# Perceiver block on one core: the last pair's MLP in two halves of 512 columns

## The chip, the cores and the metric

The kernel runs on one core of one Trainium2 chip. The metric is the time of one execution on the device in microseconds (us); lower is better. Engines are called TensorE (PE in the rows; PEld is its weight load), VectorE (DVE), ScalarE (ACT), GpSimd (POOL) and SyncE (SP, which issues the DMAs).

## What is computed

x is 32 batches of 64 rows of 256 numbers. It goes through three steps, each added to its input: an attention over 1601 context rows and the 64 rows themselves, a causal latent attention with 16 heads, and a quantised gated MLP. Only the end of the MLP matters here:

```python
def _quant_act(x):
    s = jnp.max(jnp.abs(x), axis=-1, keepdims=True) / 127.0 + EPS
    xq = jnp.clip(jnp.round(x / s), -128.0, 127.0)
    return (xq, s)

def _qlinear(x, w):
    wq, ws = _quant_weight(w)
    xq, xs = _quant_act(x)
    y = jnp.einsum('bsi,oi->bso', xq, wq)
    return y * xs * ws

gate = jax.nn.silu(_qlinear(x, w_gate))
up = _qlinear(x, w_up)
return _qlinear(gate * up, w_down)      # gate, up: 1024 wide; result: 256 wide
...
x = x + _L0_ffn_ref(_layernorm(x, axis=-1), L0_ffn_w_gate, L0_ffn_w_up, L0_ffn_w_down)
```

The scale of the down projection needs the maximum over all 1024 columns of `gate * up`, so nothing of the rounding can start before the whole row is known.

## The kernel before

Two batches make a pair of 128 rows, which fill the 128 partitions; there are 16 pairs, 0 to 15. Each pair passes through a chain of small stages on all engines, and several pairs are under way at once, so that one pair's MLP runs beside another's attention. Every stage is a function of the pair, and each engine has its order of stages written out by hand; semaphores join them. The hand-written order ends with pair 15 alone, when no other pair is left to fill the gaps.

The stages at the end of a pair, in order, with the lines that the rows show:

- `hidden_max` (L1035) and `hidden_scale` (L1043 to L1047), VectorE: the maximum of `hidden` (128 x 1024), and the factor `qh`.
- `round_hidden` (L1305), ScalarE: one ACTIVATE over 1024 columns, multiplies by `qh` and rounds by adding a large number.
- `quantise_hidden` (L1052), VectorE: one TENSOR_SCALAR over 1024 columns, clips and writes `hq` in bf16.
- `turn_hq` (L704), TensorE: eight transposes of 128 x 128 into PSUM bank 3.
- `copy_hq_t` (L1310), ScalarE: one copy of 1024 bf16 columns, PSUM to `hq_t`.
- `down` (L715), TensorE: eight matmuls of 256 columns, summed in PSUM bank 2.
- `scale_down_out` (L1318), ScalarE: PSUM bank 2 times `sd`, to `y_sb`. Then `mlp_add` (L1510), GpSimd: adds `x2`. Then `store` (L302), SyncE: the DMA of 128 KB to `out`.

`down_scale` (L1505), GpSimd, makes `sd` from the same factor and stands ahead of `mlp_add(14)` in GpSimd's order. Of the stages named in the prediction, `round_xn3` (L1284), `clip_xq` (L1003) and `copy_xq_t` (L1289) are the same three operations on 256 columns; `gate_tanh` (L1294, L1300) is ScalarE on 512 columns; `latent_add` (L984) and `gated0` (L1008) are VectorE operations with an operand in PSUM; `norm` (L1424) is GpSimd on 256 columns.

Of the kernel before, what the change touches and what calls it, by code (L numbers as in the profile page):

```python
# [5 lines left out]
ALU = mybir.AluOpType  # L6
ACT = mybir.ActivationFunctionType
AX = mybir.AxisListType
F32 = mybir.dt.float32
BF16 = mybir.dt.bfloat16  # L10

P = 128
HALF = 64
QUARTER = 32
D = 256
# [5 lines left out]
IC = INNER // P  # L21
BANK = 512
# [7 lines left out]
QMAX = 127.0  # L30
MAGIC = 1.5 * 2.0 ** 23
# [6 lines left out]
def perceiver_kernel(nc, x, ctx_new, ctx_old, ctx_rows, ctx_tail, ctx_last, consts, wq, wk, wv, wo,  # L38
# [3 lines left out]
    out_pair = out.rearrange("(n p) d -> n p d", p=P)  # L42

    with ExitStack() as ctx:
        def sb(name, shape, dt=F32):
            return ctx.enter_context(nc.sbuf_tensor(name, shape, dt))
# [13 lines left out]
        w_down_q = sb("w_down_q", [P, IC, D], BF16)  # L60
# [6 lines left out]
        ident16 = sb("ident16", [P, P], BF16)  # L67
# [38 lines left out]
        x2 = [sb(f"x2{n}", [P, D]) for n in range(2)]  # L106
# [4 lines left out]
        gate_tanh, hidden = sb("gate_tanh", [P, 2, BANK]), sb("hidden", [P, 2, BANK])  # L111
        hq = sb("hq", [P, INNER], BF16)
        hq_t = sb("hq_t", [P, IC, P], BF16)
        y_sb = [sb(f"y_sb{n}", [P, D]) for n in range(2)]
# [12 lines left out]
        def bank(n):  # L127
            return PS[:, n * BANK:(n + 1) * BANK]
# [19 lines left out]
        def latent_out(first):  # L148
# [23 lines left out]
            "wscale2_made", "wrounded01", "wrounded2", "wquant01_made", "wquant2_made", "zeros_made",  # L172
            "consts_made", "stats_made1", "stats_made2", "stats_made3", "var_made1", "var_made2",
            "var_made3", "xmax_made", "xs_made", "hs_made", "rhs_made", "wscale_made",
            "wrecip_made", "ch_made", "wclipped", "plast_made", "den1_made", "blocks_cleared",
        )}

        def due(p, each=1):

            return each * (min(p, pairs - 1) + 1)  # L180

        def due_half(p, each):

            return each * (p // 2 + 1)
# [15 lines left out]
        def _(sp):  # L200
# [84 lines left out]
            @each_pair  # L285
            def load_last(p):
                if p >= 1:
                    sp.wait_ge(s["last_part_made"], due(p - 1))
                for b in range(2):
                    sp.dma_start(last_sb[HALF * b:HALF * b + HALF, :],  # L290
                                 ctx_last[2 * p + b].partition_broadcast(HALF)).then_inc(s["last_in"], 16)

            @each_pair
            def load_x_res(p):
                if p >= 1:
                    sp.wait_ge(s["x1_made"], due(p - 1))
                sp.dma_start(x_res[:], x_pair[p]).then_inc(s["x_res_in"], 16)

            @each_pair
            def store(p):  # L300
                sp.wait_ge(s["y_made"], due(p))
                sp.dma_start(out_pair[p], y_sb[p % 2][:]).then_inc(s[f"y_out{p % 2}"], 16)  # L302
# [40 lines left out]
            load_last(14); load_rows2(14); load_mixed(15); store(9)  # L343
            load_x_res(14); load_rows1(15); load_rows2(15); store(10)
            load_last(15); load_x_res(15); store(11); store(12)
            store(13); store(14); store(15)
            for n in range(2):
                sp.wait_ge(s[f"y_out{n}"], 16 * pairs // 2)

# [1 line left out]
        def _(pe):  # L351
# [313 lines left out]
            @each_pair  # L665
            def up_0(p):
                if p < 11:
                    pe.wait_ge(s["k2_t_made"], due(p + 2))
                if p >= 12:
                    pe.wait_ge(s["k2_t_made"], due(p + 2))  # L670
                pe.wait_ge(s["gated1"], due(p))
                mlp_in(bank(5), w_up_q, 0, "up_mm0")
# [16 lines left out]
            @each_pair  # L689
            def up_1(p):  # L690
                if p >= 9:
                    pe.wait_ge(s["v_made"], due(p + 5))
                pe.wait_ge(s["xq_t_made"], due(p))
                mlp_in(bank(1), w_up_q, 1, "up_mm1")

            @each_pair
            def turn_hq(p):
                if p >= 12:
                    pe.wait_ge(s["v_heads_made"], due(p + 3))
                pe.wait_ge(s["exp_done"], due(p + 5))  # L700
                pe.wait_ge(s["hq_made"], due(p))
                t16 = bank(3)[:].bitcast(BF16)
                for c in range(IC):
                    mm = pe.transpose(t16[:, c * P:(c + 1) * P], hq[:, c * P:(c + 1) * P], ident16[:])  # L704
                mm.then_inc(s["hq_t_mm"], 1)

            @each_pair
            def down(p):
                pe.wait_ge(s["hq_t_made"], due(p))
                if p < 9:  # L710
                    pe.wait_ge(s["xq_t_made"], due(p + 1))
                if p == 0:
                    pe.wait_ge(s["wquant2_made"], 1)
                for c in range(IC):
                    mm = pe.matmul(bank(2)[:, 0:D], hq_t[:, c, :], w_down_q[:, c, :], start=(c == 0), stop=(c == IC - 1))  # L715
                mm.then_inc(s["down_mm"], 1)
# [114 lines left out]
            gate_1(14); gate_0(14); latent_out(15); up_0(14)  # L831
            up_1(14); turn_xq(15); gate_0(15); gate_1(15)
            up_1(15); turn_hq(14); up_0(15); down(14)
            turn_hq(15); down(15)

        @block.vector
        def _(dve):
# [173 lines left out]
            @each_pair  # L1011
            def times_up0(p):
                dve.wait_ge(s["gated0"], due(p))
                dve.wait_ge(s["up_mm0"], due(p))
                dve.tensor_tensor(hidden[:, 0, :], hidden[:, 0, :], bank(5), ALU.mult).then_inc(s["hidden_made0"], 1)
# [9 lines left out]
            @each_pair  # L1025
            def times_up1(p):
                dve.wait_ge(s["gated1"], due(p))
                dve.wait_ge(s["up_mm1"], due(p))
                dve.tensor_tensor(hidden[:, 1, :], hidden[:, 1, :], bank(1), ALU.mult).then_inc(s["hidden_made1"], 1)

            @each_pair
            def hidden_max(p):
                dve.wait_ge(s["hidden_made0"], due(p))
                dve.wait_ge(s["hidden_made1"], due(p))
                dve.tensor_reduce(hmax[:], hidden[:], AX.XY, ALU.max, apply_absolute_value=True).then_inc(s["hmax_made"], 1)  # L1035

            @each_pair
            def hidden_scale(p):
# [7 lines left out]
                dve.wait_ge(s["rhs_made"], due(p))  # L1046
                dve.tensor_scalar(qh[:], rhs_[:], ch[:], None, ALU.mult).then_inc(s["qh_made"], 1)  # L1047

            @each_pair
            def quantise_hidden(p):  # L1050
                dve.wait_ge(s["h_rounded"], due(p))
                dve.tensor_scalar(hq[:].rearrange("p (n c) -> p n c", n=2), hidden[:], MAGIC, QMAX,  # L1052
                                  ALU.subtract, ALU.min).then_inc(s["hq_made"], 1)

            @each_pair
            def scale_gate_up(p):
# [136 lines left out]
            times_up0(14); scale_xn3(15); hidden_max(14); clip_xq(15)  # L1193
            hidden_scale(14); quantise_hidden(14); gated1(15); gated0(15)
            times_up1(15); times_up0(15); hidden_max(15); hidden_scale(15)
            quantise_hidden(15)

        @block.scalar
        def _(act):
# [81 lines left out]
            @each_pair  # L1281
            def round_xn3(p):
                act.wait_ge(s["rxs_made"], due(p))
                act.activation(xn3[:], xn3[:], ACT.Copy, scale=rxs[:], bias=MAGIC).then_inc(s["xq_rounded"], 1)  # L1284

            @each_pair
            def copy_xq_t(p):
                act.wait_ge(s["xq_t_mm"], due(p))
                act.copy(xq_t[:], bank(2)[:, 0:P].bitcast(BF16)).then_inc(s["xq_t_made"], 1)  # L1289

            @each_pair
            def gate_tanh0(p):
                act.wait_ge(s["gate_mm0"], due(p))
                act.activation(gate_tanh[:, 0, :], bank(4), ACT.Tanh, scale=cg[:]).then_inc(s["tanh_made0"], 1)  # L1294
# [7 lines left out]
            @each_pair  # L1302
            def round_hidden(p):
                act.wait_ge(s["qh_made"], due(p))
                act.activation(hidden[:], hidden[:], ACT.Copy, scale=qh[:], bias=MAGIC).then_inc(s["h_rounded"], 1)  # L1305

            @each_pair
            def copy_hq_t(p):
                act.wait_ge(s["hq_t_mm"], due(p))
                act.copy(hq_t[:], bank(3).bitcast(BF16)).then_inc(s["hq_t_made"], 1)  # L1310

            @each_pair
            def scale_down_out(p):
                act.wait_ge(s["down_mm"], due(p))
                if p >= 2:
                    act.wait_ge(s[f"y_out{p % 2}"], due_half(p - 2, 16))
                act.wait_ge(s["sd_made"], due(p))
                act.activation(y_sb[p % 2][:], bank(2)[:, 0:D], ACT.Copy, scale=sd[:]).then_inc(s["y_scaled"], 1)  # L1318
# [91 lines left out]
            copy_hq_t(13); latent_exp1(15); latent_exp0(15); scale_down_out(13)  # L1410
            round_xn3(14); copy_xq_t(14); gate_tanh1(14); gate_tanh0(14)
            round_xn3(15); copy_xq_t(15); round_hidden(14); gate_tanh1(15)
            gate_tanh0(15); copy_hq_t(14); scale_down_out(14); round_hidden(15)
            copy_hq_t(15); scale_down_out(15)

        @block.gpsimd
        def _(pool):
# [89 lines left out]
            @each_pair  # L1507
            def mlp_add(p):
                pool.wait_ge(s["y_scaled"], due(p))
                pool.tensor_tensor(y_sb[p % 2][:], y_sb[p % 2][:], x2[p % 2][:], ALU.add).then_inc(s["y_made"], 1)  # L1510
# [73 lines left out]
            root3(14); norm3(14); gate_scale(14); hidden_factor(14)  # L1584
            mlp_add(13); root3(15); norm3(15); gate_scale(15)
            hidden_factor(15); down_scale(14); down_scale(15); mlp_add(14)
            mlp_add(15)


# [71 lines left out]
```

## Time and profile before

| | |
|---|---|
| median of 3 runs | 482.77 us (480.44 to 483.62) |
| the profiled execution, its own time | 479.63 us |
| its span, first to last instruction | 477.2 us |
| time around the span | 2.43 us |
| mean granted TensorE clock | 0.975 |
| busy: PE, DVE, ACT, POOL | 429.8, 315.1, 196.9, 192.5 us |

Start times are counted from the start of the span. A granted clock of 1.00 is TensorE's 2.4 GHz, 0.50 is 1.2 GHz. TensorE's busy share falls to a half in the last few of its 40 slices of the span: there the kernel is a chain of single operations.

### The profile page before, as it was taken

What the parts mean: (1) busy time and instruction counts of PE and PEld (TensorE: products, weight loads), DVE (VectorE), ACT (ScalarE), POOL (GpSimd) and SP (SyncE); (2) the same over time, 40 slices, a digit from 0 to 9 for tenths busy, and PEclk for the clock granted to TensorE, in tenths of its full rate; (3) what the DMA queues carried; (4) which work ended last, traced back from release to release, by engine and by line L of the source; (5) the groups of instructions that cost most, each with busy time, mean ns of one, the idle gap of its engine ahead of it and who ended that gap; (6) DMA issues with size and microseconds to landing.
All of it is one profiled execution on the core that took longest, in us unless ns stands there. A gap on an engine that the chain in (4) does not pass through costs nothing.

```text
span 477.2 us, 15018 instructions
## 1 busy us (share of the span) xinstructions
PE 429.8 (90%) x6308; PEld 277.1 (58%) x6308; DVE 315.1 (66%) x635; ACT 196.9 (41%) x475; POOL 192.5 (40%) x300
## 2 busy tenths in 40 slices
PE   3578899999998999999999999998999999987752
PEld 3245474747575675748575757566575756665421
DVE  0323356567787667777777865776667788888862
ACT  2242140526262534435261625245352636355532
POOL 2102355152636344354344354234713452745321
PEclk9979999999999999999999999999999999998887
DMA  8999999998499795959599999897593532100000
GB/s 283 408 402 340 365 377 335 402 335 264 164 327 379 265 335 198 350 193 346 195 378 341 303 370 344 297 302 274 189 342 126 191 120 91 35 14 1 25 0 22
DMA packets 49297, 119.63 MB, mean 251 GB/s; under 512 B 4560, under 2 KB 31696, under 8 KB 48848
## 3 DMA queue, kind: packets, MB, share of 16 engines
q1 hardware_dynamic: 49232, 118.69, 70.8%
q8 instruction: 50, 0.82, 0.7%
q14 instruction: 15, 0.12, 0.1%
HBM read 116.57 MB, written 2.10 MB: 249 GB/s over the span
## 4 chain that ended last, share of the span: by engine, by line
PE 76%; SPq 9%; DMA 4%; issue 4%; DVE 3%; POOL 1%; ACT 1%; POOLq 0%; DVEq 0%; ACTq 0%
PE PS L389 19%; PE PS L379 16%; PE PS L366 8%; PE PS L372 8%; PE PS L395 5%; SPq L211 4%; PE PS L590 3%; PE PS L626 3%; DMA mixed_sb<-in_ctx_tail 2%; PE PS L715 2%; PE PS L360 2%; PE PS L631 2%; PE PS L534 2%; DMA out<-y_sb 1%; PE PS L560 1%
## 5 line engine op out<-in xcount | busy, mean ns | idle before, releaser
L379 PE MATMUL PS<-ctx_t_sb,q_t 128*32 128x417 f32 x1024 | 96.1, 515 | 6.7 <-issue 3.0
L194 POOL TENSOR_TENSOR k_heads<-k_t,consts_sb 128x512 f32<-128x512 f32 x32 | 34.2, 1080 | 91.9 <-ACT k_t L1263 91.9
L1236 ACT ACTIVATE prob<-PS,minus_max 128x417 f32<-128x417 f32 x64 | 38.0, 607 | 77.7 <-DVE minus_max L873 77.7
L379 PEld LDWEIGHTS PS<-ctx_t_sb,q_t 128*32 128x32 f32 x1024 | 33.0, 109 | 59.9 <-issue 58.0
L389 PE MATMUL PS<-rows_sb,prob_t 128*64 128x256 f32 x512 | 60.6, 383 | 0.2 <-issue 0.2
L1419 POOL TENSOR_SCALAR var_eps<-mean_var 128x1 f32<-128x1 f32 x48 | 10.6, 220 | 106.2 <-DVE mean_var L841 106.2
L389 PEld LDWEIGHTS PS<-rows_sb,prob_t 128*64 128x64 f32 x512 | 35.4, 137 | 19.0 <-issue 3.1
L1305 ACT ACTIVATE hidden<-hidden,numbers 128x1024 f32<-128x1024 f32 x16 | 18.4, 1149 | 57.0 <-DVE numbers L1047 57.0
L1424 POOL TENSOR_SCALAR xn<-x,mean_var,rstd 128x256 f32<-128x256 f32 x32 | 40.1, 1254 | 2.2
L845 DVE STREAM_TRANSPOSE prob_t<-prob 128x1024 f32<-128x1024 f32 (+1 forms) x32 | 32.9, 1035 | 3.6 <-ACT prob L1236 2.5
L972 DVE RECIPROCAL o_t<-PS 128x256 f32<-128x256 f32 x16 | 28.1, 1756 | 10.7 <-PE PS L631 10.1
L1421 POOL TENSOR_TENSOR rstd<-var_eps,minus_half 128x1 f32<-128x1 f32 x48 | 30.5, 635 | 4.0
L389 PE MATMUL PS<-rows_end_sb,prob_t 128*64 128x256 f32 x256 | 31.1, 385 | 0.0
L867 DVE TENSOR_REDUCE max<-PS 128x2 f32<-128x834 f32 x16 | 16.4, 1026 | 16.7 <-PE PS L379 16.7
L389 PEld LDWEIGHTS PS<-rows_end_sb,prob_t 128*64 128x64 f32 x256 | 17.0, 136 | 13.7 <-issue 6.5
L366 PE MATMUL PS<-xn_t,wk_sb 128*128 128x128 f32 x128 | 19.4, 299 | 2.9 <-ACT xn_t L1210 2.9
L395 PE MATMUL PS<-w_up_q,xq_t 128*128 128x512 bf16 x64 | 19.6, 395 | 1.4 <-issue 0.9
L366 PEld LDWEIGHTS PS<-xn_t,wk_sb 128*128 128x128 f32 x128 | 17.7, 208 | 5.5 <-ACT xn_t L1210 4.0
L715 PE MATMUL PS<-w_down_q,hq_t 128*128 128x256 bf16 x128 | 18.4, 292 | 2.3 <-ACT hq_t L1310 2.3
L395 PE MATMUL PS<-w_gate_q,xq_t 128*128 128x512 bf16 x64 | 19.6, 407 | 0.9 <-ACT xq_t L1289 0.9
L1424 POOL TENSOR_SCALAR xn<-x_ln,mean_var,rstd 128x256 f32<-128x256 f32 x16 | 19.8, 1237 | 1.4
L861 DVE TENSOR_REDUCE max<-PS 128x2 f32<-128x834 f32 x16 | 16.3, 1017 | 6.1 <-PE PS L379 6.1
(134 smaller groups left out, 889.7 us busy)
## 6 DMA issues: line engine op xcount, KB each, us to landing
rows_sb<-in_ctx_rows SPq DMA_DIRECT2D x64, 512.0 KB, 8.3
ctx_t_sb<-in_ctx_old SPq DMA_DIRECT2D x32, 834.0 KB, 9.9
ctx_t_sb<-in_ctx_new SPq DMA_DIRECT2D x32, 770.0 KB, 11.3
rows_end_sb<-in_ctx_rows SPq DMA_DIRECT2D x32, 512.0 KB, 6.5
x_ln<-in_x SPq DMA_DIRECT2D x16, 128.0 KB, 11.0
last_sb<-in_ctx_last SPq DMA_DIRECT2D x32, 64.0 KB, 9.3
mixed_sb<-in_ctx_tail SPq DMA_DIRECT2D x32, 64.0 KB, 6.0
x_res<-in_x SPq DMA_DIRECT2D x16, 128.0 KB, 7.7
```

The lines of the kernel that those rows point to most:

```text
L194: return eng.tensor_tensor(dst, src.rearrange("p (b k) -> p b k", b=2).unsqueeze(2).to_broadcast([P, 2, GH, HALF]), head_rows.unsqueeze(1) ...
L366: mm = pe.matmul(dst[:, e * P:(e + 1) * P], w[:, d, e * P:(e + 1) * P], src_t[:, d, :], start=(d == 0), stop=(d == DC - 1))
L372: mm = pe.matmul(dst, src_t[:, d, :], w[:, d, :], start=(d == 0), stop=(d == DC - 1))
L379: mm = pe.matmul(bank(i)[quarter(g), 0:SLOTS], q_t[:, d, quarter(i)], ctx_t_sb[p % 2][b][:, g, d, :], start=(d == 0), stop=(d == DC - 1))
L389: mm = pe.matmul(dst[half(b), 0:D], prob_t[:, c, 2 * b:2 * b + 2, :], rows, start=start and c == chunks[0], stop=stop and c == chunks[-1], ...
L395: mm = pe.matmul(dst, xq_t[:, d, :], w[:, d, n * BANK:(n + 1) * BANK], start=(d == 0), stop=(d == DC - 1))
L715: mm = pe.matmul(bank(2)[:, 0:D], hq_t[:, c, :], w_down_q[:, c, :], start=(c == 0), stop=(c == IC - 1))
L845: return dve.transpose(prob_t[:, lo:hi].rearrange("p c i q -> p i c q"), src)
L972: dve.reciprocal(out_t(), latent_out(P)).then_inc(s["rsum2_made"], 1)
L1236: ins = act.activation(prob[:, i, 1:1 + SLOTS], bank(i)[:, 0:SLOTS], ACT.Exp, bias=minus_max[:, i:i + 1], scale=1.0 / D ** 0.5, accum_out= ...
L1421: pool.tensor_tensor(rstd[n][:], var_eps[n][:], minus_half[:], ALU.pow).then_inc(s[f"rstd_made{n}"], 1)
L1424: pool.tensor_scalar(dst[:], src[:], mean_var[n][:, 0:1], rstd[n][:], ALU.subtract, ALU.mult)\
```

## The change

For pair 15 alone, `round_hidden`, `quantise_hidden`, `turn_hq`, `copy_hq_t` and the start of `down` are replaced by forms that work on columns 0 to 511 and then on columns 512 to 1023, each half with its own count on new semaphores. The transposes of the second half go to PSUM bank 0 instead of bank 3. The down projection keeps its eight matmuls in the same order; it waits for the first copy ahead of matmul 0 and for the second ahead of matmul 4. The output is no longer made by `scale_down_out(15)` on ScalarE and `mlp_add(15)` on GpSimd: one VectorE instruction reads PSUM bank 2, multiplies by `sd` and adds `x2`, and the store waits for that. Pairs 0 to 14 are unchanged.

```diff
+            def store_last():
+                sp.wait_ge(s["last_y_made"], 1)
+                sp.dma_start(out_pair[15], y_sb[1][:]).then_inc(s["y_out1"], 16)
...
-            store(13); store(14); store(15)
+            store(13); store(14); store_last()
...
+            def turn_last_hq():
+                pe.wait_ge(s["hq_t_made"], due(14))
+                pe.wait_ge(s["q2_made"], due(15))
+                for n in range(2):
+                    pe.wait_ge(s["last_hq_made"], n + 1)
+                    t16 = bank((3, 0)[n]).bitcast(BF16)
+                    for c in range(4):
+                        at = (4 * n + c) * P
+                        mm = pe.transpose(t16[:, c * P:(c + 1) * P], hq[:, at:at + P], ident16[:])
+                    mm.then_inc(s["last_hq_t_mm"], 1)
+
+            def last_down():
+                pe.wait_ge(s["y_scaled"], due(14))
+                for c in range(IC):
+                    if c % 4 == 0:
+                        pe.wait_ge(s["last_hq_t_made"], c // 4 + 1)
+                    mm = pe.matmul(bank(2)[:, 0:D], hq_t[:, c, :], w_down_q[:, c, :], start=(c == 0), stop=(c == IC - 1))
+                mm.then_inc(s["down_mm"], 1)
...
-            turn_hq(15); down(15)
+            turn_last_hq(); last_down()
...
+            def quantise_last_hidden():
+                for n in range(2):
+                    dve.wait_ge(s["last_rounded"], n + 1)
+                    dve.tensor_scalar(hq[:, n * BANK:(n + 1) * BANK], hidden[:, n, :], MAGIC, QMAX, ALU.subtract, ALU.min)\
+                        .then_inc(s["last_hq_made"], 1)
...
+            def last_output():
+                dve.wait_ge(s["down_mm"], due(15))
+                dve.wait_ge(s["sd_made"], due(15))
+                dve.wait_ge(s["y_out1"], due_half(13, 16))
+                dve.scalar_tensor_tensor(out=y_sb[1][:], in0=bank(2)[:, 0:D], scalar=sd[:], in1=x2[1][:],
+                                         op0=ALU.mult, op1=ALU.add).then_inc(s["last_y_made"], 1)
...
-            quantise_hidden(15)
+            quantise_last_hidden(); last_output()
...
+            def round_last_hidden():
+                act.wait_ge(s["qh_made"], due(15))
+                for n in range(2):
+                    act.activation(hidden[:, n, :], hidden[:, n, :], ACT.Copy, scale=qh[:], bias=MAGIC).then_inc(s["last_rounded"], 1)
+
+            def copy_last_hq_t():
+                for n in range(2):
+                    act.wait_ge(s["last_hq_t_mm"], n + 1)
+                    half = hq_t[:, 4 * n:4 * n + 4, :].rearrange("p c q -> p (c q)")
+                    act.copy(half, bank((3, 0)[n])[:, 0:D].bitcast(BF16)).then_inc(s["last_hq_t_made"], 1)
...
-            gate_tanh0(15); copy_hq_t(14); scale_down_out(14); round_hidden(15)
-            copy_hq_t(15); scale_down_out(15)
+            gate_tanh0(15); copy_hq_t(14); scale_down_out(14); round_last_hidden()
+            copy_last_hq_t()
...
-            mlp_add(15)
```

## Rows read from the trace of the kernel before

**Rows 1.** End of the chain of waits: start us, length us, what.

```profile
468.37 0.68 POOL y_sb L1510
469.05 5.15 issue
474.20 0.76 POOLq L44
```

**Rows 2.** Timeline, last 10 us: start, length, engine, line, op, tiles [idle before <-releaser].

```profile
467.78 0.21 DVE L1047 TENSOR_SCALAR numbers<-numbers 128x1 f32<-128x1 f32 x1
468.02 1.15 ACT L1305 ACTIVATE hidden<-hidden,numbers 128x1024 f32<-128x1024 f32 x1 [1.21 <-DVE numbers L1047]
...
468.33 0.72 POOL L1510 TENSOR_TENSOR y_sb<-y_sb,x 128x256 f32<-128x256 f32 x1
...
469.20 0.69 DVE L1052 TENSOR_SCALAR hq<-hidden 128x1024 bf16<-128x1024 f32 x1 [1.21 <-ACT hidden L1305]
...
470.04 0.61 PE L704 MATMUL PS<-ident,hq 128*128 128x128 bf16 x8 [3.74 <-DVE hq L1052]
470.69 1.01 ACT L1310 COPY hq_t<-PS 128x1024 bf16<-128x1024 bf16 x1 [1.52 <-PE PS L704]
...
471.76 1.89 PE L715 MATMUL PS<-w_down_q,hq_t 128*128 128x256 bf16 x8 [1.10 <-ACT hq_t L1310]
473.68 0.47 ACT L1318 ACTIVATE y_sb<-PS,numbers 128x256 f32<-128x256 f32 x1 [1.98 <-PE PS L715]
474.23 0.72 POOL L1510 TENSOR_TENSOR y_sb<-y_sb,x 128x256 f32<-128x256 f32 x1 [5.18 <-ACT y_sb L1318]
```

**Rows 3.** Timeline of SyncE after 471 us: the last store's issue.

```profile
474.98 0.33 SPq L302 DMA_DIRECT2D out<-y_sb  x1
```

**Rows 4.** Timeline, 462 to 467 us: 512-column ScalarE operations, and pair 14's down projection.

```profile
462.71 0.69 ACT L1300 ACTIVATE gate_tanh<-PS,numbers 128x512 f32<-128x512 f32 x1 [0.99 <-PE PS L395]
...
463.30 0.68 ACT L1294 ACTIVATE gate_tanh<-PS,numbers 128x512 f32<-128x512 f32 x1
...
465.26 1.05 PE L715 MATMUL PS<-w_down_q,hq_t 128*128 128x256 bf16 x8 [0.33 <-ACT hq_t L1310]
```

**Rows 5.** By source line, the 256-column forms: ns min/median/max, first and last start.

```profile
L1284 ACT ACTIVATE xn<-xn,numbers x16: 497/508/524, 109.0 to 458.6; 128x256 f32<-128x256 f32 x16
...
L1003 DVE TENSOR_SCALAR xq<-xn x16: 252/283/512, 110.0 to 459.6; 128x256 bf16<-128x256 f32 x16
...
L1289 ACT COPY xq_t<-PS x16: 372/372/379, 111.7 to 460.3; 128x256 bf16<-128x256 bf16 x16
```

**Rows 6.** By source line, VectorE with an operand in PSUM, same columns.

```profile
L984 DVE TENSOR_TENSOR x<-PS,x1b x16: 415/424/426, 99.7 to 454.3; 128x256 f32<-128x256 f32 x16
...
L1008 DVE SCALAR_TENSOR_TENSOR hidden<-gate_tanh,PS x16: 628/678/689, 119.2 to 464.1; 128x512 f32<-128x512 f32 x16
```

**Rows 7.** Windows: stretch, us, busy per engine, granted clock, DMA share, GB/s.

```profile
465.20:469.90 4.70, 1.05 (x8) 0.70 (x8) 3.29 (x7) 1.62 (x3) 0.96 (x2) 1.00 0.00 0
470.00:470.60 0.60, 0.56 (x8) 0.46 (x8) 0.00 (x0) 0.00 (x0) 0.00 (x0) 1.00 0.52 181
470.70:471.70 1.00, 0.00 (x0) 0.00 (x0) 0.00 (x0) 1.00 (x1) 0.00 (x0) 0.50 0.00 0
471.70:473.70 2.00, 1.89 (x8) 1.04 (x8) 0.00 (x0) 0.02 (x1) 0.00 (x0) 0.50 0.00 0
```

**Rows 8.** Timeline of GpSimd and VectorE where the two overlap, at 394 and 341 us.

```profile
393.92 1.24 POOL L1424 TENSOR_SCALAR xn<-x,mean_var,rstd 128x256 f32<-128x256 f32 x1
...
394.79 0.92 DVE L1052 TENSOR_SCALAR hq<-hidden 128x1024 bf16<-128x1024 f32 x1
...
341.21 1.60 POOL L1424 TENSOR_SCALAR xn<-x,mean_var,rstd 128x256 f32<-128x256 f32 x1
...
341.87 0.68 DVE L1052 TENSOR_SCALAR hq<-hidden 128x1024 bf16<-128x1024 f32 x1
```

**Rows 9.** The tile y_sb over the whole span: its 16 stores.

```profile
DMA to landing us min/median/max: 1.7/3.8/9.8
```

More of the change, by code:

```diff
@@ L174, in perceiver_kernel @@
             "var_made3", "xmax_made", "xs_made", "hs_made", "rhs_made", "wscale_made",
-            "wrecip_made", "ch_made", "wclipped", "plast_made", "den1_made", "blocks_cleared",
+            "wrecip_made", "ch_made", "wclipped", "plast_made", "den1_made", "blocks_cleared", "last_y_made", "last_rounded", "last_hq_made", "last_hq_t_mm", "last_hq_t_made",
         )}
```

## The prediction

> **What bounds the kernel now.** I read the page's busy shares and slices first. TensorE is busy for 90% of the span, but not at its end, and the change touches only the end, so a share of the span says nothing about it. The chain of waits should name the last steps, and its end misleads: it follows GpSimd's last add to the engine's end and puts 5.15 us before it down to "issue" [rows 1]. So I turned to the timeline of the last 10 us [rows 2], which the reader should follow as a relay with one runner at a time. The factor is known at 467.99 (467.78 + 0.21). ScalarE rounds 468.02 to 469.17; VectorE clips 469.20 to 469.89; TensorE turns 470.04 to 470.65; ScalarE copies 470.69 to 471.70; TensorE projects 471.76 to 473.65; ScalarE scales 473.68 to 474.15; GpSimd adds 474.23 to 474.95; SyncE issues the store at 474.98 [rows 3]. From factor to issue 6.99 us pass, each operation starting 0.03 to 0.15 us after the one before. After the issue come 1.7 us to landing, the least of the 16 stores [rows 9], and about half a microsecond to the end of the span at 477.2. No engine has other work here but GpSimd, whose add for pair 14 runs 468.33 to 469.05 [rows 2]. What is taken out of this relay comes off the end one for one; nothing ahead of the factor changes in content or order, and I cost that part at nothing.
>
> The granted clock matters for one step: it is 1.00 (2.4 GHz) until the turns are done and 0.50 (1.2 GHz) from then to the end [rows 7]. The fall follows a stretch in which TensorE did nothing from 466.31 to 470.04 and then 0.61 us of transposes. The down projection of pair 15 took 1.89 us; the same eight matmuls of pair 14 took 1.05, at full clock [rows 4, 7].
>
> **The costs of the halves.** An operation on 512 columns lies between those on 256 and on 1024, one third of the way from the first, if a fixed part and a part per column make it up. Rounding: 0.508 for 256 [rows 5], 1.15 for 1024 [rows 2], so 0.51 + 0.64 / 3 = 0.72; the tanh on 512 columns, 0.69, agrees [rows 4]. Clipping: 0.28 and 0.69, so 0.42. Copying: 0.372 and 1.01, so 0.59. Bounds are half of the whole (0.58, 0.35, 0.51) and 0.1 more than the estimate. A second ScalarE half starts before the first ends: the two tanhs start 0.59 apart, 0.10 less than one lasts [rows 4]; so 0.62 apart for rounding. Four transposes cost no less than 0.31, half of 0.61; some of that is filling the array, so I take 0.39 and keep 0.31 to 0.45.
>
> **The collision.** The first clip now wants to start at 468.77, while GpSimd's add for pair 14 runs until 469.05. Today the clip starts after it. Where a clip started inside a GpSimd operation it took 0.92 instead of 0.69, 0.23 more; in another case the clip took 0.68 and GpSimd's operation was the one that grew, from 1.24 to 1.60 [rows 8]. So 0 to 0.23; I take 0.20, as the first of these, where GpSimd had begun long before, is nearest. The delayed add feeds only store 14, issued near 469.1, which has four microseconds to spare.
>
> The Trainium skill (SBUF — State Buffer, section "Who interferes with whom") says that whichever of the two takes the shared ports first keeps them for its whole instruction and the other is fully blocked. The trace bears out that one waits, though 0.92 is a little less than a full wait would make of it (0.37 more than 0.69). By that rule the clip would wait 0.28 here, and the sum below would be 0.08 us smaller.
>
> **The sum, step by step**, on the times of this execution:
> - Rounding 0: 468.02 to 468.74. Rounding 1: 468.64 to 469.36, 0.19 later than the whole is today.
> - Clip 0: 468.77 to 469.39 (0.42 + 0.20). Clip 1: 469.42 to 469.84; it could start at 469.39 anyway, so most of the collision ends there.
> - Turn 0 starts 0.15 after its clip, as today: 469.54 to 469.93. Turn 1: 469.99 to 470.38.
> - Copy 0: 469.97 to 470.56. Copy 1: about 470.46 to 471.05, against 471.70 for the whole.
> - Down, first four matmuls, from 470.62. At half clock the eight need 1.89 and the fifth comes up at about 471.5, after copy 1 has landed, so it waits for nothing and the last ends at 472.51. Today 473.65: **1.14 us earlier**, which is just the earlier start (470.62 against 471.76).
> - The output. VectorE has 256 columns with an operand in PSUM: 0.424 as an add, and 0.678 for this form on 512 [rows 6]; I take 0.43 (0.35 to 0.5), started 0.03 after the matmuls. Today 473.65 to 474.95 are 1.30 us, two operations (0.47 + 0.72) and two handoffs. **0.84 us earlier.** The result stands at 472.97, against 474.95.
>
> Together 1.98 us. The waits that are added cost little: behind each half's wait on VectorE and ScalarE stands only the next half; behind `last_output`'s, nothing; the matmuls behind the wait for copy 1 are the ones that need it. The waits for pair 14's copy and output and for pair 13's store were over by 467. On SyncE the last store stands behind store 14, issued by 469.1. Its own landing stays at 1.7, as nothing else moves data by then. GpSimd and ScalarE end earlier, and nobody waits for that.
>
> Clock: if down(15) ran at full clock in both kernels, today's output would be at 471.76 + 1.05 + 1.30 = 474.11. The new one's first four end by 471.2, copy 1 is in use from 471.11, four more take about 0.6, the output is there at 472.2: 1.9 us. Full before and half after gives 474.11 - 472.97 = 1.14; half before and full after gives 474.95 - 472.2 = 2.8. With 0.2 for the other bounds, the forecast's own span is 0.9 to 3.0 us gained. The profiled execution would go from 479.63 to 477.65. It lies 3.1 us below the median of the runs, so I subtract from the median: 482.77 - 1.98 = **480.8**.
>
> **The rivals.**
> - *The earlier return keeps the clock up.* TensorE comes back at 469.5 instead of 470.0 and never rests longer than half a microsecond from there. If that keeps the granted clock at 1.00 to the end where it fell at about 470.7 before, the gain is 2.8 and the time 480.0. Against it: the work in the stretch before 470.7 stays small, 0.8 us of transposes and one or two matmuls where 0.61 was not enough [rows 7].
> - *The halves give nothing and the output alone does.* This is the change not doing what it says: if second halves queue behind first ones so that the projection starts where it does today, only 0.84 is left, and the time is 481.9. It would need each half to cost nearly the whole, and a 256-column copy takes 0.37 against 1.01 [rows 2, 5].
> - *The earlier store lands late.* The last store is now issued about 3.9 us after store 14 instead of 5.9. Landing took 3.8 us in the median of 16 stores and 9.8 at worst [rows 9], though those were the ones beside loads. From 1.98 us over today's 1.7 on, that is from a landing of 3.7, the kernel is slower; at 9.8 it ends 6.1 us later: 488.9. Against it: store 14 would have landed 2 us before, and no loads are left.
>
> **How the numbers follow.** Forecast 0.72 (480.8), clock kept 0.18 (480.0), output only 0.08 (481.9), late landing 0.02 (up to 488.9). A gain of 2 us is 0.4% and the three runs of before spread over 3.2 us, so the state of the median counts for more than my costs: I allow 1.7 us either side for it and add 0.9 for the costs, 478.2 to 483.3. About 1% (4.8 us) is what a measurement of this kernel can tell from no change; faster by that needs the clock kept and luck with the runs, 0.05; slower needs the late landing, 0.02; within it 0.93.
>
> **What would show it.** In the changed kernel's timeline, counted from the end of L1047: the first clip starts about 0.8 us later and shows 0.5 to 0.7 us; the first turn about 1.55, the first matmul of down 2.6, the end of down 4.5 at half clock or 3.7 at full, VectorE's output 5.0, the store's issue 5.0 against 6.99 today, landing 1.7. A fifth matmul that starts more than 0.3 us after the fourth means that the copy is late, which I expect only at full clock. It is wrong if the distance from factor to issue shrinks by under 1 us or over 3, or if anything ahead of the factor moves by a microsecond.

## The result and the profile after

| | before | changed |
|---|---|---|
| median, 15 runs each | 480.55 us (478.60 to 484.47) | 478.03 us (475.17 to 481.04) |
| ratio | | 0.9935 (95% interval 0.9906 to 0.9964) |
| profiled execution | 479.63 us | 475.17 us |
| its span | 477.2 us | 473.0 us |

The change makes the kernel faster by 0.65%, less than 1% but clear of no change (the quotient of the two medians is 0.9948, or 2.5 us, inside the same interval). The forecast was 480.8 us with a range of 478.2 to 483.3. The time lies 0.17 us below that range. Why can be seen from the base: the three runs of before that stood ahead of the prediction have a median of 482.77, and fifteen have 480.55.

The end of the changed kernel's timeline (start, length, engine, line, operation; line numbers have moved with the added functions: L1346 and L1075 are the rounding and the clip in halves, L719 the turns, L1352 the copies, L727 the down projection, L1088 the output) answers to [rows 2, 3]:

```profile
465.67 0.21 DVE L1070 TENSOR_SCALAR numbers<-numbers 128x1 f32<-128x1 f32 x1
465.92 1.33 ACT L1346 ACTIVATE hidden<-hidden,numbers 128x512 f32<-128x512 f32 x2 [1.17 <-DVE numbers L1070]
...
466.21 0.73 POOL L1557 TENSOR_TENSOR y_sb<-y_sb,x 128x256 f32<-128x256 f32 x1
466.67 1.04 DVE L1075 TENSOR_SCALAR hq<-hidden 128x512 bf16<-128x512 f32 x2 [0.79 <-ACT hidden L1346]
466.97 0.33 SPq L306 DMA_DIRECT2D out<-y_sb  x1
...
467.37 0.79 PE L719 MATMUL PS<-ident,hq 128*128 128x128 bf16 x8 [3.14 <-DVE hq L1075]
...
467.79 1.07 ACT L1352 COPY hq_t<-PS 128x512 bf16<-128x512 bf16 x2 [0.55 <-PE PS L719]
...
468.52 1.78 PE L727 MATMUL PS<-w_down_q,hq_t 128*128 128x256 bf16 x8 [0.36 <-ACT hq_t L1352]
470.34 0.48 DVE L1088 SCALAR_TENSOR_TENSOR y_sb<-PS,numbers,x 128x256 f32<-128x256 f32 x1 [2.64 <-PE PS L727]
470.86 0.33 SPq L301 DMA_DIRECT2D out<-y_sb  x1
```

The factor is known at 465.88 (465.67 + 0.21), the store goes out at 470.86: 4.98 us, where the kernel before needed 6.99 [rows 2, 3]. So the part that the change touches gained 2.01 us; 1.98 were forecast. The chain of waits of the changed kernel (start, length, what) shows the same relay, now with halves. Only first halves appear in it ahead of the projection (0.73, 0.57, x4, 0.59), and all eight matmuls follow without a gap, so the second halves cost the relay nothing:

```profile
465.92 0.73 ACT hidden L1346
466.64 0.02 issue
466.67 0.57 DVE hq L1075
467.24 0.14 issue
467.37 0.40 PE PS L719 x4
467.77 0.02 issue
467.79 0.59 ACT hq_t L1352
468.39 0.14 issue
468.52 1.80 PE PS L727 x8
470.32 0.02 issue
470.34 0.48 DVE y_sb L1088
```

The single durations of the halves, from the changed kernel by tile (ns min/median/max, first and last start), against the interpolation of 0.72, 0.42 and 0.59:

```profile
L1346 ACT ACTIVATE hidden<-hidden,numbers x2: 707/714/722, 465.9 to 466.5; 128x512 f32<-128x512 f32 x2
L1075 DVE TENSOR_SCALAR hq<-hidden x2: 426/492/559, 466.7 to 467.3; 128x512 bf16<-128x512 f32 x2
```
```profile
L1352 ACT COPY hq_t<-PS x2: 585/588/591, 467.8 to 468.3; 128x512 bf16<-128x512 bf16 x2
```

The granted clock (windows, with the busy times in the order PE, PEld, DVE, ACT, POOL, then clock) falls in the changed kernel too [rows 7], after TensorE had rested 3.1 us and turned the halves. It fell some 0.1 us into the projection, where it had fallen ahead of it before, so the projection took 1.78 instead of 1.89:

```profile
464.30:467.30 3.00, 0.00 (x0) 0.00 (x0) 1.99 (x6) 1.78 (x3) 0.96 (x2) 1.00 0.00 0
467.30:468.60 1.30, 0.86 (x9) 0.57 (x10) 0.41 (x1) 0.81 (x2) 0.00 (x0) 1.00 0.29 101
468.70:470.40 1.70, 1.61 (x8) 0.82 (x6) 0.06 (x1) 0.17 (x1) 0.00 (x0) 0.50 0.00 0
```

But the whole span is 4.1 us shorter, and the factor, ahead of which nothing was changed, came at 465.88 instead of 467.99. These other 2.1 us are what the experiments had to explain. The profiled execution is the fastest of the fifteen (475.17), so part of them must be expected from the choice of the profile alone. Theory A: the change gains 2.0 us in two separate terms, and the rest is spread between executions. Theory B: the changed program also runs faster ahead of the factor.

### The profile page after: what moved, and what is told of

The parts are those of the page before. It is cut to its first block, busy times and chain, and to the rows that moved or that the text cites. A ratio compares the mean times of both kernels' runs of the same rounds, so it can differ in the third digit from the quotient of the medians.

```text
span 473.0 us, 14996 instructions
## 1 busy us (share of the span) xinstructions
PE 429.9 (91%) x6283; PEld 278.4 (59%) x6308; DVE 315.8 (67%) x637; ACT 196.8 (42%) x476; POOL 191.9 (41%) x299
## 4 chain that ended last, share of the span: by engine, by line
PE 78%; SPq 9%; DVE 4%; issue 3%; DMA 3%; POOL 2%; ACT 1%; DVEq 0%; POOLq 0%; ACTq 0%
PE PS L393 18%; PE PS L383 16%; PE PS L370 8%; PE PS L376 8%; PE PS L399 5%; SPq L211 3%; PE PS L594 3%; PE PS L738 3%; PE PS L630 3%; DMA mixed_sb<-in_ctx_tail 2%; PE PS L364 2%; PE PS L635 2%; PE PS L538 2%; PE PS L564 1%; SPq L290 1%
## 5 line engine op out<-in xcount | busy, mean ns | idle before, releaser
L1341 ACT ACTIVATE hidden<-hidden,numbers 128x1024 f32<-128x1024 f32 x15 | 17.2, 1149 | 57.7 <-DVE numbers L1070 57.7
L376 PE MATMUL PS<-wv_sb,xn_t 128*128 128x256 f32 x64 | 18.2, 410 | 2.4 <-ACT prob L1272 2.4
L370 PE MATMUL PS<-xn_t,wq_sb 128*128 128x128 f32 x128 | 19.3, 298 | 0.3 <-issue 0.3
L1058 DVE TENSOR_REDUCE numbers<-hidden 128x1 f32<-128x1024 f32 x16 | 19.3, 1209 | 0.2
```

Source lines behind the costliest of these rows:

```text
L370: mm = pe.matmul(dst[:, e * P:(e + 1) * P], w[:, d, e * P:(e + 1) * P], src_t[:, d, :], start=(d == 0), stop=(d == DC - 1))
L376: mm = pe.matmul(dst, src_t[:, d, :], w[:, d, :], start=(d == 0), stop=(d == DC - 1))
```

## The experiments

The first eight kernels are told with the distance from the factor to the last store's issue. It is read from one profile and doesn't move with the spread ahead of the factor, though the clock moves it by up to 0.4 us, as will be seen. Six of them also have a ratio to the kernel before, from 12 runs each against 35 (the first four) or 23 (the sixth and seventh); the fifth and eighth ran once.

### The two parts alone, the semaphores alone, and the change again

Output only (the halves undone):

```diff
-            turn_last_hq(); last_down()
+            turn_hq(15); down(15)
...
-            quantise_last_hidden(); last_output()
+            quantise_hidden(15); last_output()
...
-            gate_tanh0(15); copy_hq_t(14); scale_down_out(14); round_last_hidden()
-            copy_last_hq_t()
+            gate_tanh0(15); copy_hq_t(14); scale_down_out(14); round_hidden(15)
+            copy_hq_t(15)
```

> Only the output of pair 15 changes: VectorE alone writes it, the 1024 columns stay whole. Theory A (the gain is two separate terms, all of it behind the factor of pair 15): from the end of L1047's operation for pair 15 to the last store's issue 6.15 us instead of 6.99 (0.84 less: VectorE about 0.45 to 0.5 in place of 1.30), nothing ahead of the factor moves beyond its run-to-run spread, ratio 0.998. Theory B (a changed program also runs faster ahead of the factor, which is why the change measured 0.9935): the factor itself comes about 1 us earlier than in the kernel before, ratio 0.996.

Measured: 479.41 us, ratio 0.9974 (0.9949 to 1.0000). From its timeline:

```profile
466.63 0.21 DVE L1070 TENSOR_SCALAR numbers<-numbers 128x1 f32<-128x1 f32 x1
...
470.61 1.89 PE L738 MATMUL PS<-w_down_q,hq_t 128*128 128x256 bf16 x8 [1.10 <-ACT hq_t L1357]
472.53 0.48 DVE L1088 SCALAR_TENSOR_TENSOR y_sb<-PS,numbers,x 128x256 f32<-128x256 f32 x1 [3.78 <-PE PS L738]
473.05 0.33 SPq L301 DMA_DIRECT2D out<-y_sb  x1
```

466.84 to 473.05 are 6.21 us, 0.78 less than 6.99. The term was 0.84; the one VectorE operation takes 0.48 instead of 0.43, and the rest is as forecast.

Halves only (the output undone):

```diff
-            quantise_last_hidden(); last_output()
+            quantise_last_hidden()
...
-            copy_last_hq_t()
+            copy_last_hq_t(); scale_down_out(15)
...
-            store(13); store(14); store_last()
+            store(13); store(14); store(15)
...
+            mlp_add(15)
```

> Only the halves: rounding to down projection in two halves, the output by ScalarE and GpSimd as before. Theory A: factor to issue 5.85 us (1.14 less than 6.99 at half clock), ratio 0.9976. Rival (the halves give nothing because second halves queue behind first ones): 6.99, ratio 1.000. Theory B: the same distance as A, but the factor about 1 us earlier, ratio 0.995.

Measured: 479.52 us, ratio 0.9980 (0.9956 to 1.0003). The factor at 470.68 (470.47 + 0.21), the issue at 476.53:

```profile
470.47 0.21 DVE L1070 TENSOR_SCALAR numbers<-numbers 128x1 f32<-128x1 f32 x1
```
```profile
476.53 0.33 SPq L306 DMA_DIRECT2D out<-y_sb  x1
```

5.85 us: the halves are worth 1.14, as forecast, and the rival in which second halves queue is out. The factor came 2.7 us later than in the profile of before, though this program has all the new functions of the halves. That isn't what theory B expects, but it is one profile.

Semaphores only:

```diff
-            "wrecip_made", "ch_made", "wclipped", "plast_made", "den1_made", "blocks_cleared",
+            "wrecip_made", "ch_made", "wclipped", "plast_made", "den1_made", "blocks_cleared", "last_y_made", "last_rounded", "last_hq_made", "last_hq_t_mm", "last_hq_t_made",
```

> The kernel before with the five new semaphores named and never used. Theory A (the gain beyond 2.0 us is run-to-run spread in the part ahead of the factor): ratio 1.000 within its interval, factor to issue 6.99, and the factor of pair 15 anywhere within some 2 us of the 467.99 of the kernel before. Theory B (something in the program's set-up moves the part ahead): ratio 0.997 to 0.998.

Measured: 481.22 us, ratio 0.9995 (0.9965 to 1.0024); factor to issue 6.99 us, the factor itself at 471.81. That is 3.8 us later than in the first profile, in a kernel that differs in names alone, so the factor's time in a single profile decides nothing.

The changed kernel, unaltered, beside its parts:

> The changed kernel unaltered, on the same chip as its two parts. Theory A: factor to issue 4.98 us again (1.14 and 0.84 add up), ratio 0.9958 (2.0 us of 480.5), and the factor's own time differs from the 465.88 of its first profile. Theory B: ratio 0.9935 again and the factor about 2 us earlier than in the kernel before.

Measured: 478.83 us, ratio 0.9986 (0.9955 to 1.0017). The ratio of the first measurement, 0.9935, lies outside this interval, and theory A's 0.9958 inside both. The factor came at 467.14 and the issue at 472.40: 5.26 us, not 4.98. The rows say why:

```profile
468.63 1.01 PE L719 MATMUL PS<-ident,hq 128*128 128x128 bf16 x8 [3.06 <-DVE hq L1075]
...
469.99 1.87 PE L727 MATMUL PS<-w_down_q,hq_t 128*128 128x256 bf16 x8 [0.34 <-ACT hq_t L1352]
```
```profile
468.20:469.70 1.50, 1.01 (x8) 0.70 (x8) 0.71 (x2) 0.75 (x2) 0.01 (x1) 0.50 0.25 87
```

Here the granted clock had fallen before the turns, not between them and the projection; the turns took 1.01 us where they took 0.79, and the projection started 0.2 later after the factor and took 1.87, all of it at half clock, instead of 1.78. The sum of the two parts' ratios, 1 - 0.0026 - 0.0020 = 0.9954, agrees with the sum of their distances, 0.78 + 1.14 = 1.92 us of 480.2, or 0.9960, though each ratio's interval is about as wide as its effect. Theory B gets no support. Its 0.995 for the halves and its 0.9935 for the repeat lie outside the measured intervals. Its 0.996 for the output and 0.997 to 0.998 for the semaphores lie inside theirs, so a shift of less than a microsecond ahead of the factor isn't excluded. The profiles can't exclude it either: with changed code at the end (six, up to the sixth experiment) the factor comes at 467.8 in the mean, from 465.88 to 470.68; in the kernel before (seven, with the semaphores, the eighth experiment and the four repeats below) at 468.6, from 466.37 to 471.81.

### The collision

```diff
-            hidden_factor(15); down_scale(14); down_scale(15); mlp_add(14)
+            hidden_factor(15); down_scale(14); down_scale(15)
+            pool.wait_ge(s["last_hq_made"], 2)
+            mlp_add(14)
```

> The changed kernel, but GpSimd's add for pair 14 waits until both halves of pair 15 are clipped, so the first clip meets no GpSimd operation. My theory (the collision costs 0.20 us, of a range 0 to 0.23): first clip 0.42 instead of 0.6, factor to the last store's issue 4.8 instead of 4.98 us. Rival (the clip isn't slowed, the halves are just longer than interpolated): 4.98. Store 14 goes out about 1 us later and delays nothing.

Measured: one execution, 476.12 us. The clips, and the row that ends the relay:

```profile
L1075 DVE TENSOR_SCALAR hq<-hidden x2: 426/426/427, 467.7 to 468.3; 128x512 bf16<-128x512 f32 x2
```
```profile
466.73 0.21 DVE L1070 TENSOR_SCALAR numbers<-numbers 128x1 f32<-128x1 f32 x1
...
471.80 0.33 SPq L301 DMA_DIRECT2D out<-y_sb  x1
```

Both clips take 0.426, where the first took 0.559 beside GpSimd's add. Factor to issue is 466.94 to 471.80, 4.86 us. The granted clock fell at the same step as in the first profile of the changed kernel (the projection took 1.80 here, 1.78 there), so the two can be compared. So the collision is real and costs 0.13 us for the clip and 0.12 for the kernel; I had taken 0.20. In the changed kernel the clip started at 466.67 and the add ended at 466.94. A clip that waited for the whole of the add, as the Trainium skill's rule has it (SBUF — State Buffer, "Who interferes with whom"), would have lost 0.27; this one lost half of that. The add's end is GpSimd's record, and times on that engine are rough in the profile; the clip's 0.559 and 0.426 are VectorE's.

### The clock held up by idle matmuls

The idle matmuls write PSUM bank 6, which nobody reads by then.

```diff
+            def keep_busy(n):
+                pe.wait_ge(s["x2_made"], due(15))
+                for k in range(n):
+                    pe.matmul(bank(6), xq_t[:, 0, :], w_gate_q[:, 0, 0:BANK], start=True, stop=True)
...
-            turn_last_hq(); last_down()
+            keep_busy(11); turn_last_hq(); last_down()
```

> The changed kernel with eleven idle matmuls of 512 columns (they write PSUM bank 6, which nobody reads) between pair 14's down projection and pair 15's first turn. If the clock that TensorE is granted at the end depends on its idleness there: granted clock 1.00 through pair 15's down projection, which then takes about 1.2 us with the wait for the second copy instead of 1.78 to 1.87, factor to issue 4.2 us, ratio 0.994. If the clock falls all the same (or the idle matmuls run past the first clip): 5.0 us or more, ratio 0.996.

Measured: 476.84 us, ratio 0.9940 (0.9906 to 0.9975). Timeline and windows:

```profile
467.26 2.54 PE L714 MATMUL PS<-w_gate_q,xq_t 128*128 128x512 bf16 x11
...
468.91 0.21 DVE L1075 TENSOR_SCALAR numbers<-numbers 128x1 f32<-128x1 f32 x1
...
470.61 0.79 PE L724 MATMUL PS<-ident,hq 128*128 128x128 bf16 x8 [0.81 <-DVE hq L1080]
...
471.76 1.03 PE L732 MATMUL PS<-w_down_q,hq_t 128*128 128x256 bf16 x8 [0.36 <-ACT hq_t L1357]
...
473.35 0.33 SPq L301 DMA_DIRECT2D out<-y_sb  x1
```
```profile
471.70:472.90 1.20, 1.03 (x8) 0.65 (x8) 0.07 (x1) 0.41 (x1) 0.00 (x0) 1.00 0.00 0
```

The granted clock stays at 1.00 through the projection, which takes 1.03 instead of 1.78, and factor to issue is 469.12 to 473.35, 4.23 us as expected. Both profiles with these matmuls (this one and the next) show it, and none of the four with halves and without them. It also shows that the second copy is no wait at full clock: I had expected one, which would have made the projection 1.2 us. The ratio stands for 2.9 us and the distance is shorter than that of the kernel before by 6.99 - 4.23 = 2.76.

The same with eighteen more of them earlier:

```diff
-            up_1(14); turn_xq(15); gate_0(15); gate_1(15)
+            up_1(14); keep_busy(18); turn_xq(15); gate_0(15); gate_1(15)
```

> As the one before it, and eighteen more idle matmuls ahead of pair 15's turn of xq, where TensorE rests 4.8 us. If the clock follows idleness: gate and up projections of pair 15 at full clock too, from the clip of xq to the factor 7.3 us instead of 8.35, factor to issue 4.2, ratio 0.992. Otherwise 8.35 and 5.0, ratio 0.996.

Measured: 475.94 us, ratio 0.9909 (0.9883 to 0.9934), the fastest kernel here. Pair 15's gate projection, in this kernel and then in the changed one:

```profile
461.81 1.04 PE L399 MATMUL PS<-w_gate_q,xq_t 128*128 128x512 bf16 x4 [0.46 <-ACT xq_t L1330]
```
```profile
458.62 1.89 PE L399 MATMUL PS<-w_gate_q,xq_t 128*128 128x512 bf16 x4 [0.46 <-ACT xq_t L1325]
```

In the changed kernel the four gate matmuls ran at clock 0.50. From the clip of xq to the factor 7.50 us pass (460.72 to 468.22) where they were 8.35 (457.53 to 465.88): 0.85 gained, 1.05 expected. Factor to issue is 4.23 again (468.22 to 472.45). The two together are 3.6 us off the kernel before; the ratio stands for 4.4, with 3.6 inside its interval.

The kernel before with the eleven idle matmuls:

```diff
-            turn_hq(15); down(15)
+            keep_busy(11); turn_hq(15); down(15)
```

> The kernel before with the eleven idle matmuls ahead of pair 15's turns. If the full clock is kept, the down projection takes 1.05 instead of 1.89 and factor to issue is 6.15 instead of 6.99 us; if not, 6.99. With the run of the changed kernel beside it this gives the change's worth at full clock, for which I had 1.9 us.

Measured: one execution, 479.06 us. The projection took 1.24, because the clock fell to 0.50 in its midst; factor to issue is 468.73 to 475.08, 6.35 us. Against the 1.05 of a whole projection at full clock this cost 0.19. Without it the distance would be 6.16 by this estimate, and at full clock the change would be worth 6.16 - 4.23 = 1.9 us, the figure of the prediction.

```profile
472.50 1.24 PE L720 MATMUL PS<-w_down_q,hq_t 128*128 128x256 bf16 x8 [1.10 <-ACT hq_t L1315]
```
```profile
472.50:473.10 0.60, 0.60 (x6) 0.54 (x7) 0.00 (x0) 0.00 (x0) 0.00 (x0) 1.00 0.00 0
473.30:473.70 0.40, 0.40 (x3) 0.00 (x0) 0.00 (x0) 0.00 (x0) 0.00 (x0) 0.50 0.00 0
```

### Where executions of one kernel differ

Four more profiles of the kernel before, unaltered.

> The kernel before, unaltered: the first of four profiles that ask where its executions differ. Theory A (the spread lies ahead of pair 15's factor): factor to issue 6.99 us in each, 6.1 to 7.3 where the clock falls elsewhere, while the factor's own time differs by 3 us or more over the four and most of that is there at pair 0's hidden maximum (122.9 us in the first profile). Rival (the spread lies in the clock of the last 25 us): the times at pair 0 agree within 0.5 us and the difference comes after 430 us.

> The second of the four profiles of the kernel before, unaltered; both expectations are those of the first.

> The third of the four profiles of the kernel before, unaltered; both expectations are those of the first.

> The fourth of the four profiles of the kernel before, unaltered; both expectations are those of the first.

Measured: 477.75, 481.13, 477.52 and 479.94 us. The maximum of the hidden columns (L1035), first of pair 0, then of pair 15, in the first profile of before, and then in the two of the four that lie furthest apart at pair 0:

```profile
122.87 1.21 DVE L1035 TENSOR_REDUCE numbers<-hidden 128x1 f32<-128x1024 f32 x1
```
```profile
121.09 1.21 DVE L1035 TENSOR_REDUCE numbers<-hidden 128x1 f32<-128x1024 f32 x1
```
```profile
124.39 1.21 DVE L1035 TENSOR_REDUCE numbers<-hidden 128x1 f32<-128x1024 f32 x1
```
```profile
466.02 1.22 DVE L1035 TENSOR_REDUCE numbers<-hidden 128x1 f32<-128x1024 f32 x1
```
```profile
464.58 1.22 DVE L1035 TENSOR_REDUCE numbers<-hidden 128x1 f32<-128x1024 f32 x1
```
```profile
466.99 1.22 DVE L1035 TENSOR_REDUCE numbers<-hidden 128x1 f32<-128x1024 f32 x1
```

| execution | pair 0 | pair 12 | pair 15 | factor to issue |
|---|---|---|---|---|
| first profile of before | 122.9 | 424.5 | 466.0 | 6.99 |
| four repeats | 122.2, 122.5, 121.1, 124.4 | 422.3, 425.0, 422.6, 425.6 | 464.4, 467.9, 464.6, 467.0 | 7.40, 6.99, 7.00, 6.99 |
| semaphores only | 124.6 | 426.9 | 469.8 | 6.99 |
| changed, both profiles | 121.2, 122.2 | 422.3, 423.2 | 463.9, 465.2 | 4.98, 5.26 |

Over the six executions of the kernel before (the one with unused semaphores among them) the times at pair 15 span 5.4 us. At pair 0, before 125 us, they already span 3.5 (121.09 to 124.55). The way from pair 0 to pair 15 then differs by 3.1 us (342.2 to 345.3), partly the other way, so the two spans don't add up. The first quarter is a source of about the same size as the rest. Most of the difference between the two at pair 0 is still there at pair 12. Of the later part, the way from pair 12 to pair 15 takes 41.4 to 42.9 us, and its order goes with the granted clock: in the shortest that is 0.91 between 425 and 445 us and 0.93 between 445 and 468, in the two longest 0.83 and 0.78. No run separates the clock from the rest there. The last 7 us differ by more than 0.01 only in the first repeat (7.40). There the clock had fallen before the turns, which took 1.01 us instead of 0.61 [rows 2]:

```profile
468.43 1.01 PE L704 MATMUL PS<-ident,hq 128*128 128x128 bf16 x8 [3.32 <-DVE hq L1052]
```

So both of my expectations held in part: the spread lies ahead of the factor, and it arises both in the first quarter and after it. What sets it in the first quarter isn't settled: DMAs keep the 16 engines full there (busy share 1.04 between 20 and 100 us), and no run took that apart.

## Why the prediction was wrong

Its steps on the kernel held, and small errors in them cancelled. Its step on the base did not hold.

- *The sum.* Forecast 1.98 us from factor to issue, measured 2.01 in the first profile of the changed kernel and 1.73 in the second, where the clock fell earlier. Against the repeat of the kernel before whose clock also fell before the turns, the second gained 7.40 - 5.26 = 2.14. By terms: halves 1.14 forecast and 1.14 measured alone; output 0.84 and 0.78; collision 0.20 and 0.13. The interpolated durations were right to 0.01 us. That 2.01 comes so near 1.98 is in part luck: the collision was 0.07 smaller, but the handoff from the first copy to the projection took 0.14 instead of 0.06; the projection was 0.11 shorter because it began at full clock, and the VectorE operation 0.05 longer than taken.
- *The clock.* Forecast as half clock through the projection: so it was in both profiles of the changed kernel, except that in the first profile the projection began at full clock for some 0.1 us. The rival in which the earlier return keeps the clock up did not come about by itself. What it would be worth, 2.8 us in all, was right: 6.99 - 4.23 = 2.76 with idle matmuls.
- *The other rivals.* The halves are worth their 1.14, and no late landing shows: the span ends 2.1 us after the last store's issue in the changed kernel (470.86 to 473.0) and 2.2 us after it before (474.98 to 477.2).
- *The step that failed* is "I subtract from the median: 482.77 - 1.98", with 1.7 us on either side for the state of the median. The median of the kernel before is 480.55 of 15 runs, 480.16 of 35 and 480.42 of 23. Single runs of the 35 go from 476.11 to 483.35 with a standard deviation of 1.65 us; the median of three drawn from them lies between 478.5 and 481.8 nine times in ten, and reaches 482.77 in fewer than one draw of a hundred. Among the fifteen, to which the three belong, it does so in 15 of a hundred. So 482.77 was a high draw, and how rare a one depends on the set. The base was 2.2 us too high, more than the 1.7 allowed, and the text had a warning in hand that it only noted: the profiled execution stood 3.1 us below that median. With a base of 480.55 the same sum gives 478.6, 0.5 us above what was measured; with the 480.16 of the second measurement it gives 478.2, 0.6 us below the 478.83 measured there, which lies inside the range of the forecast.
- *A sign that misled.* The prediction calls itself wrong if anything ahead of the factor moves by a microsecond. The factor moved by 2.1 us, but in the five profiles of the unaltered kernel before it lies anywhere from 466.37 to 469.84, so this sign can't tell a change from the spread.
- *What the first ratio overstates.* 0.9935 is 3.1 us, and the part that the change touches gained 2.0. Measured again the ratio is 0.9986 (1.3 us between the medians, where the first time it was 2.5). The two together are what 0.9958 looks like at this spread; no cause beyond the 2.0 us was found in any kernel.

## What to carry to other kernels

At the very end of a kernel, where one operation waits for the last, a step cut in halves gains what its first half finishes earlier: here 1.14 us of a 7 us relay with four handoffs, and folding the last two operations into one gains a whole operation with its handoff. Measure such an edit by the distance between two fixed points in the trace, not by the total, whose median of three was off by more than the edit is worth. The distance has its own small spread, here 0.3 to 0.4 us, by where the clock falls; compare profiles in which it falls at the same step. And look at the clock of the engine that rests in that relay: filling its rest was worth 0.75 us more.

## What the runs showed of the hardware that I had not expected

- A clip that began 0.27 us before GpSimd's add ended took 0.559 instead of 0.426: it lost about half of the overlap, as far as GpSimd's recorded end can be trusted.
- Eleven matmuls of 512 columns in TensorE's rest (2.54 us at clock 1.00) kept the granted clock at 1.00 through the projection in the changed kernel; in the kernel before, whose projection comes later after them, it fell to 0.50 in the midst of the projection.
- The kernel before, profiled five times, and once more with five unused semaphores, reached pair 0's hidden maximum between 121.1 and 124.6 us.
- Where the granted clock was lower between 425 and 468 us, the same work from pair 12 to pair 15 took longer: 41.4 us at 0.91 and 0.93, 42.9 at 0.83 and 0.78.
